# Other places for the u products, the slot-task phases and the inverse sums, alternating slot sums, and the last shares on VectorE

## The diff under test

In the slot task, the sums of the two batches alternate instead of following one another. For the last task alone, the multiplication by the inverse of the shares' sum goes from GpSimd to VectorE. In the convolution, fewer u products stand in step 9 and more in step 10, TensorE issues them ahead of the task's first place in a step, and the phases have other places. In rope, the even phase of a step stands behind the inverse sums, the first transpose and the first projection instead of ahead of them.

```diff
@@ ffn_pe, j == 10 @@
-                for m in range(2):
-                    for t in range(TILES):
+                for t in range(TILES):
+                    for m in range(2):
                         ins = nc.tensor.matmul(F[m * SLOTS:(m + 1) * SLOTS, 0:D + 1], alpha[:, 2 * t + m, :],
                                                rows1[:, m * TILES + t, :], start=(t == 0), stop=(t == TILES - 1))
@@ ffn_pool @@
-            if j == 9:
+            if j == 9 and k < LAST:
                 pool.wait_ge(s_ainv, k + 1)
                 nc.gpsimd.tensor_tensor(alpha, alpha, each(alpha_inv[:, :], SLOTS), ALU.mult).then_inc(s_alpha, 1)
@@ ffn_dve, j == 9 @@
                 nc.vector.reciprocal(alpha_inv[:, :], alpha_sum[:, :]).then_inc(s_ainv, 1)
+                if k == LAST:
+                    dve.wait_ge(s_ainv, k + 1)
+                    nc.vector.tensor_tensor(alpha, alpha, each(alpha_inv[:, :], SLOTS), ALU.mult).then_inc(s_alpha, 1)
@@ convolution @@
-            U_BESIDE = {GROUPS + 0: range(0, 2), GROUPS + 1: range(2, 8), GROUPS + 2: range(8, 16)}
+            U_BESIDE = {GROUPS + 0: range(0, 2), GROUPS + 1: range(2, 4), GROUPS + 2: range(4, 16)}
...
-            SIDE = {(0, 8.5): 0, (0, 8): 1, (0, 11.5): 2, (0, 11): 3, (1, 0.5): 4, (1, 0): 5, (1, 1.5): 6, (1, 1): 7,
-                    (1, 2): 8, (1, 3.5): 9, (1, 5.5): 10, (1, 8.5): 11, (1, 8): 12, (1, 9.5): 13, (1, 10.5): 14, (1, 11): 15,
-                    (2, 0.5): 16, (2, 0): 17, (2, 1.5): 18, (2, 1): 19, (2, 2.5): 20, (2, 2): 21, (2, 3.5): 22, (2, 3): 23}
+            SIDE = {(0, 8): 0, (0, 9.5): 1, (0, 10.5): 2, (0, 11.5): 3, (1, 0.5): 4, (1, 0): 5, (1, 1.5): 6, (1, 1): 7,
+                    (1, 2): 8, (1, 3.5): 9, (1, 4): 10, (1, 7.5): 11, (1, 8): 12, (1, 9.5): 13, (1, 9): 14, (1, 11.5): 15,
+                    (1, 11): 16, (2, 0.5): 17, (2, 0): 18, (2, 1): 19, (2, 2.5): 20, (2, 2): 21, (2, 3.5): 22, (2, 3): 23}
...
@@ convolution, TensorE step @@
                             pe_scores(pe, it, s)
-                        conv_side(pe, ffn_pe, prep_pe, it, s + 0.5)
                         if more and s == XT_STEP:
                             pe_xt(pe, it + 1)
                         if more and s in U_BESIDE:
                             pe_u(pe, it + 1, U_BESIDE[s])
+                        conv_side(pe, ffn_pe, prep_pe, it, s + 0.5)
                         if 0 <= s - PT_LAG < GROUPS:
@@ rope @@
-            STEP = ["x", "s0", "f0", "r", "t0", "q0", "s1", "t1", "t2", "f1", "q1", "v", "s2", "q2", "t3", "t4"]
+            STEP = ["x", "s0", "r", "t0", "q0", "f0", "s1", "t1", "t2", "f1", "q1", "v", "s2", "q2", "t3", "t4"]
```

## The computation

```python
x = x + attn_a(layernorm(x))   # 16 heads of 64, windows of 5 rows x 16 tokens and token 0
x = x + ffn(layernorm(x))
x = x + attn_b(layernorm(x))   # rope, causal, 16 heads of 64
x = x + ffn(layernorm(x))

def ffn(x):                    # 64 slots, top 8
    logits = (gelu([x, slot_mean] @ w1 + b1) @ w2 + b2) / (abs(tau) + 0.1)
    v, i = top_k(logits, 8)
    alpha = (one_hot(i, 64) * softmax(v)[..., None]).sum(-2)
    si = einsum('bts,btd->bsd', alpha, x) / (alpha.sum(1) + 1e-8)[..., None]
    S_new = gru(si, S)
    y = layernorm(S_new + attention(S_new))
    return einsum('bts,bsd->btd', alpha, y @ wvp + bvp) @ wo + bo
```

## Where the time went without the edit

| | |
|---|---|
| time, median of 3 runs | 1467.88 us (1467.09 to 1469.19) |
| time of the profiled execution | 1464.01 us |
| its span | 1462.2 us |
| granted TensorE clock, mean | 0.966 |
| TensorE busy | 1344.8 us (92%) |
| VectorE busy | 848.7 us (58%) |
| ScalarE busy | 836.8 us (57%) |
| GpSimd busy | 378.9 us (26%) |

### Its profile

The page is one execution under the profiler, slowest core; times in us unless marked ns, Lnnn a source line. Parts: engine busy times, 40 slices in busy tenths (PEclk is TensorE's granted clock), DMA queues, the critical chain, the costliest instruction groups (busy, mean ns, idle before and its releaser), DMA issues.

```text
span 1462.2 us, 27018 instructions
## 1 busy us (share of the span) xinstructions
PE 1344.8 (92%) x10138; PEld 1037.2 (71%) x10138; DVE 848.7 (58%) x2171; ACT 836.8 (57%) x2128; POOL 378.9 (26%) x402
## 2 busy tenths in 40 slices
PE   5999999999999996899999899999899998999973
PEld 4778878797887874567767667777567776667652
DVE  3436255453635456776766686676586766676533
ACT  2453353526344332678677587676676775776731
POOL 1114142123304113422322232232232323223000
PEclk8999999999999997899999999999999999999995
DMA  5421000000000001111111011011011111011000
GB/s 173 90 61 30 1 1 2 0 2 1 1 1 1 1 1 58 58 37 42 40 54 49 16 59 37 30 66 52 22 45 45 46 57 45 33 41 44 16 0 15
DMA packets 38480, 50.20 MB, mean 34 GB/s; under 512 B 7696, under 2 KB 19792, under 8 KB 37968
## 3 DMA queue, kind: packets, MB, share of 16 engines
q1 hardware_dynamic: 36736, 47.16, 9.8%
q10 hardware_dynamic: 1616, 1.32, 0.3%
HBM read 10.70 MB, written 4.19 MB: 10 GB/s over the span
## 4 chain that ended last, share of the span: by engine, by line
PE 42%; DVE 8%; ACT 5%; issue 3%; POOL 2%; DMA 0%; SPq 0%; POOLq 0%; DVEq 0%; PEldq 0%
PE bank L1606 10%; PE bank L1654 8%; PE bank L1636 8%; PE bank L1589 5%; PE bank L1680 3%; ACT r_prob L1720 3%; DVE r_ntop L1830 3%; PE bank L1585 2%; PE bank L1629 1%; POOL r_crossed L1767 1%; PE bank L1614 1%; PE bank L532 1%; DVE r_xn L224 1%; PE bank L482 1%; DVE r_ctxT L1864 1%
## 5 line engine op out<-in xcount | busy, mean ns | idle before, releaser
L1720 ACT ACTIVATE r_prob<-bank,r_ntop 128x512 f32<-128x512 f32 (+3 forms) x512 | 264.7, 526 | 228.2 <-DVE r_ntop L1830 227.0
L1830 DVE TENSOR_REDUCE r_ntop<-bank 128x1 f32<-128x512 f32 (+3 forms) x512 | 220.6, 482 | 85.4 <-PE bank L1614 84.5
L1767 POOL TENSOR_TENSOR r_crossed<-r_crossed,rope_sb 128x512 f32<-128x512 f32 x128 | 170.5, 1335 | 265.5 <-DMA r_crossed<-r_straight 265.5
L1606 PE MATMUL bank<-r_kT,r_qT 64*128 64x256 f32 (+1 forms) x1536 | 196.4, 375 | 26.0 <-ACT r_prob L1720 25.2
L1636 PE MATMUL bank<-ident,r_prob 128*128 128x128 f32 x1280 | 178.2, 279 | 6.5 <-ACT r_ctxT L1731 6.4
L1606 PEld LDWEIGHTS bank<-r_kT,r_qT 64*128 64x128 f32 x1536 | 128.6, 192 | 77.3 <-issue 71.7
L1636 PEld LDWEIGHTS bank<-ident,r_prob 128*128 128x128 f32 x1280 | 146.5, 142 | 26.9 <-issue 17.9
L1654 PE MATMUL bank<-r_probT,r_vals 128*64 128x512 f32 (+3 forms) x1024 | 151.9, 439 | 0.0
L1189 ACT ACTIVATE prob<-shifted 128x392 f32<-128x392 f32 x64 | 34.5, 540 | 202.1 <-DVE shifted L1341 202.1
L1736 ACT ACTIVATE r_probT<-bank 128x512 f32<-128x512 f32 x256 | 147.5, 609 | 2.8 <-PE bank L1636 2.8
L1272 POOL TENSOR_TENSOR prob<-prob,inv 128x392 f32<-128x392 f32 x64 | 55.5, 867 | 337.7 <-DVE inv L1348 337.7
(11 more groups left out here) (245 smaller groups left out, 2358.8 us busy)
## 6 DMA issues: line engine op xcount, KB each, us to landing
r_crossed<-r_straight SPq DMA_DIRECT2D x256, 128.0 KB, 2.0
wqkv_sb<-in_L_attn_a_w_qkv_dram SPq DMA_DIRECT2D x1, 1536.0 KB, 7.9
wide<-in_L_attn_b_wqkv_dram SPq DMA_DIRECT2D x3, 512.0 KB, 3.6
out_dram<-x SPq DMA_DIRECT2D x6, 256.0 KB, 2.8
unmixed<-cmat SPq DMA_DIRECT2D x8, 128.0 KB, 3.2
wide<-unmixed SPq DMA_DIRECT2D x1, 1024.0 KB, 4.7
mixed<-wide SPq DMA_DIRECT2D x1, 1024.0 KB, 4.5
cmat<-mixed SPq DMA_DIRECT2D x8, 128.0 KB, 5.4
```

The costliest lines, as they stand in the source:

```text
L1606: nc.tensor.matmul(dst[e][:, at + lo:at + hi], qT[rows[e], p, t * P:(t + 1) * P], kT[rows[e], p, lo:hi], start=(at + lo == 0), stop=False, ...
L1720: ins = nc.scalar.activation(prob[:, p % 2, e, OFF[t]:OFF[t] + w], SB[sring.slot((p, n, e))][:, at:at + w], ACT.Exp, bias=ntop[:, p % 2, e ...
L1767: nc.gpsimd.tensor_tensor(crossed[:, g % C, :], crossed[:, g % C, :], rope_sb[:, 1, :], ALU.mult)\
L1830: ins = nc.vector.tensor_reduce(ntop[:, p % 2, e, t:t + 1], SB[sring.slot((p, n, e))][:, at:at + w], AX_X, ALU.max, negate=True)
```

## Timing with the edit

Run time went down by 0.61%.

| | before | changed |
|---|---|---|
| time, median | 1469.19 us | 1460.21 us |
| lowest to highest of 19 runs each | 1465.35 to 1476.79 us | 1453.80 to 1466.96 us |
| ratio, 95% interval | | 0.9939 [0.9921, 0.9957] |
| span of the traced execution | 1462.2 us | 1455.4 us |
| TensorE busy | 1344.8 us | 1341.5 us |

The kernel became 9 us faster; the two traced executions lie 6.8 us apart. Of the 19 times before, split by the gap in them, 11 are up to 1469.6 us (median 1467.1) and 8 from 1472.5 us (median 1474.5); of the changed kernel 12 have the higher clock (median 1459.0) and 7 the lower (1465.0). The change is worth 8.1 us in one group and 9.4 us in the other.

A forecast was written before the change was run, and what follows sets the result against it. The prediction took TensorE to bound both the convolution and rope. From 1467.9 us it subtracted 3.1 and 0.7 (slot sums), 0.35 (last multiplication) and 1 (places): 1462.8, said as 1463.0 us, range 1457.0 to 1469.0 us.

The forecast's parts named there:

- TensorE bounds both stages, so its shorter work counts: Convolution and rope: TensorE busy 61.90 of 65 and 666.31 of 700 us; reordering alone wins at most the idle 5%.
- An instruction of the sums falls from 110 to 82 ns, 3.1 us in seven tasks and 0.7 in the last: Slot sums: alternating output halves saves 28 ns on each of 16 instructions per task, 0.45 us for each of seven.
- The last multiplication is 0.35 us shorter on VectorE: Last task's shares, in its chain: 1.05 us on GpSimd becomes 0.70 us, as a VectorE subtraction over as many elements takes.
- The last task becomes 1.05 us shorter in all: Last slot task, running alone as one chain: 0.7 us less from the sums and 0.35 us less from the multiplication.
- The places bring 1 us: Convolution's task phases and rope's even phase: 1 us gain over all the convolution, possibly off by several us either way.
- Rope's place of the even phase: Rope: the even phase moves behind the transposes; no gain of its own was stated.
- The way to the other side, twelve u products in one step meeting unfinished results: Convolution: 1 us lost in each of seven batches, nothing won by alternating, 1474 us; slower by over 0.2%: chance 0.09.

## Afterwards

### Why the prediction was right in direction and total, and where it missed

The prediction was 1463.0 us, 1457 to 1469, for a measured 1460.2. As a gain that is 4.9 us forecast and 9.0 us measured, so direction and total were right and the size was little more than half.

The main cause that is shown lies in the convolution, and it is the new places: alone they took four undisturbed batches from 259.7 to 256.5 us, the stretch from there to rope from 363.1 to 360.2 us, and the whole from 1467.04 to 1463.92 us (ratio 0.9971 [0.9943, 0.9999]). The second part is the alternating sums. They take 4.4 us off TensorE's own work (14.1 to 9.7 us). On top of the new places they took the four batches from 256.5 to 255.7 us and the stretch to rope from 360.2 to 358.9 us. The changed kernel without them has a ratio of 0.9964 [0.9939, 0.9989] to the kernel before, with them 0.9939 [0.9921, 0.9957]; the step is 3.7 us, but the two intervals overlap.

How much the sums brought in rope stays open. Rope is 2.4 us shorter in the trace of the changed kernel, but its batches that hold sums only 0.2 us (461.4 to 461.2 us, at 2.4 GHz in both); the other 2.2 us lie in batches without sums, and the clock was low for 47.8 us of rope before and 41.0 us after. Against the same kernel with the long sums, those batches are 1.3 us shorter (462.5 to 461.2). Over the seven kernels that keep each sum in a half of its own, the two with short sums have the shortest such batches, 460.9 and 461.2 us; the five with long sums took 461.4 to 463.6 us, a spread of 2.2 us, and the sums of rope lost 2.0 us in busy time (6.4 to 4.4).

- *TensorE bounds both stages, so its shorter work counts.* Right in the convolution with the new places: 0.8 us there for 1.0 us of sums. It wasn't so with the old places: with the alternating sums alone the four batches took 260.0 us against 259.7, the two that hold the sums 0.4 us less each, the two behind them 0.5 us more each. Why the old places gave the 1.0 us back isn't settled; the waits that the trace names rose by only 0.5 us, from 8.8 to 9.3.
- *An instruction of the sums falls from 110 to 82 ns, 3.1 us in seven tasks and 0.7 in the last.* The mechanism was right; both prices were off, and the sum came out near by luck. The 110 ns average over two clocks, as the last task ran at 1.2 GHz; at 2.4 GHz the sums cost 100 ns an instruction, and 82 ns would have saved 2.0 us in seven tasks. Measured were 69 ns, so seven tasks save 3.5 us of TensorE's work and the last 0.9 (2.92 to 2.01 us). The price of 82 ns came from products of another line in which half the rows alternate. That it is the two halves of the output partitions, and not the change of sum, is shown: with both batches alternating in one half an instruction at 2.4 GHz covered 123 ns. The Trainium skill, "TensorE: Matmul & The Clock Gate", Part 3, says that products with few output columns run side by side in the array, three of 32 columns 2.38 times as fast as one after the other. The trace agrees in kind, with 100 to 69 ns, 1.45 times, for two of 64. The same part says that a weight load overlaps running products only when its row group differs. By this trace's records, in which the ends of products are modelled, it overlaps them here too, though all products use the same 128 rows, and in either order: a load takes 137 ns (median), longer than the 100 or 69 ns from one instruction to the next. Here the measurement differs from the page and is what counts; what the alternation changed is the time that the 128 loads cover, 12.0 to 7.6 us:

```profile
L482 PEld LDWEIGHTS bank<-rows,wide 128*64 128x64 f32 x128 | 7.6, 147 | 11.2 <-DVE wide L637 8.7 <-issue 2.5
```

- *The last multiplication is 0.35 us shorter on VectorE.* As forecast: 1.05 to 0.70 us.
- *The last task becomes 1.05 us shorter in all.* From rope's last output products to the end it was only 0.4 us (55.2 to 54.8). The sums and the multiplication gave 0.9 and 0.35 us, but the six products behind the sums took 1.66 us at 1.2 GHz where they had taken 0.95 at 2.4. Two kernels with long sums also had the lower clock there, and their ends took 56.2 and 56.5 us. So part of the gain was covered by the clock that this execution had.
- *The places bring 1 us.* This is the step that was most off. The convolution's places brought 3.2 us in four batches, 2.9 from the fourth transpose of x to rope. Read as "3 us stand idle per batch", the idle time looked hard to reach; by line it was two waits with a remedy each. 4.1 us in the four batches were waits for VectorE's copy of z, the results of the products with the windows, where two products with the windows stood back to back, and 2.2 us were waits for ScalarE's copy of u, where a third u product stood right behind two. With the phases moved alone the z waits fell to 1.0 us but the batches only to 258.7 us; the other 2.2 us came when the u products' new sharing was added. A part was given back: the waits for the transposed windows rose from 1.2 to 3.0 us.
- *Rope's place of the even phase.* It had no number of its own. Alone it took 6.1 us of waits away and put 6.1 us in other places; rope took 848.0 us against 848.3, and the ratio was 1.0005 [0.9976, 1.0034].
- *The way to the other side, twelve u products in one step meeting unfinished results.* It didn't come: in the four batches the waits for u vanished instead of rising. (By its own numbers this way comes to 1467.9 + 7 - 0.35 = 1474.6 us, not 1474.)

The whole gain of 9 us is more than the 6.8 us between the two traces, whose differences by stage are 4.0, 2.4 and 0.4. One kernel's times spread as widely as the gain, because they fall into two groups, which the mean granted clock tells apart. Split at a mean clock of 0.962, the medians of each run and of the kernel before on the same chip are (us, number of executions in brackets):

| changed from the kernel before | higher clock | before | lower clock | before |
|---|---|---|---|---|
| the alternating sums alone | 1465.0 (5) | 1465.3 (17) | 1471.7 (7) | 1475.0 (12) |
| the convolution's places alone | 1463.3 (7) | 1465.3 (17) | 1469.6 (5) | 1475.0 (12) |
| rope's place alone | 1467.3 (6) | 1465.3 (17) | 1475.7 (6) | 1475.0 (12) |
| new phases, old sharing of the u products | 1466.6 (8) | 1467.1 (16) | 1470.9 (4) | 1474.3 (7) |
| everything but the sums | 1461.4 (7) | 1467.1 (16) | 1469.6 (5) | 1474.3 (7) |
| everything | 1459.0 (12) | 1467.1 (11) | 1465.0 (7) | 1474.5 (8) |

In the last row the times before are split by the gap in them. Without the sums the gain is 5.8 and 4.8 us, with them 8.1 and 9.4, so the timed runs too speak for a share of the sums on top of the places. The groups are small, and the two give different sizes, so the traces carry the attribution and the timed runs its sign and total.

### What to carry to other kernels

Before calling an engine bound at 97% busy, list its waits by line in one period of the loop. Here two waits that return, 4.1 and 2.2 us in 260, were worth 3.2 us once small independent blocks of work stood in their places. When a ring has two banks and its consumer stands behind a chain of another task, issue two and turn to other work. Alternate products with 64 output columns between the halves of the partitions (100 to 69 ns here), and don't alternate two sums within one half (123 ns). When two traces are compared, look at the granted clock first, and set batches at the same clock beside each other: rope's 2.4 us shrank to 0.2 that way.

### What the runs showed of the hardware that was not expected

- Alternating two sums in the same 64 output partitions took 123 ns an instruction at 2.4 GHz, against 100 ns when four products of one sum follow each other and 69 ns when the sums alternate between the halves. Why the order costs that isn't settled.
- TensorE's granted clock early in the kernel differs between executions. Between 50 and 80 us it was 1.00 on average in the trace of the kernel before and 0.72 in that with the sums alone, where nothing in the program differs yet; TensorE was busy for 28.53 and 29.21 of these 30 us, and the second execution was 9 us behind at 205 us. That is as much as the whole change brought. Of the eight traces the two with this early stretch at 1.2 GHz are the two with a mean clock of 0.960; the six others have 0.964 to 0.970.
- In the last task, six products took 0.95 us in the kernel before (clock 1.00) and 1.66 us in the changed kernel (0.50). The length of the sums ahead of them doesn't settle which one an execution gets: with the old order it was 0.95 us in three kernels and 1.67 in two. Both kernels with the short sums had 1.66.
